# Bins, slots and message slots compared tile by tile with a scalar; turned probabilities read from PSUM

## The edit

The bins, the slots and the message slots are compared in four VectorE instructions a quad, each with the number of its tile's edge as a scalar per partition, where one instruction compared two broadcast operands for all four tiles. The bins are compared with the float32 column instead of the bf16 one. The transposed probabilities get one PSUM tile a group and are read from there when messages are weighed; the SBUF tile `probs`, ScalarE's copy to it and its semaphore go, and TensorE itself waits until the last use of the PSUM tile has been read. (The list of semaphore names, which loses `probs_set`, is left out below.)

```diff
@@ -629,9 +629,9 @@
 
 def bins_hot(dve, sh, cols, to, it, d, k):
 
-    return dve.tensor_tensor(to, sh.bins_b[:, None, :].to_broadcast([P, QUAD, HALVES]),
-                             cols.bin_b[:, quad_tiles(it, d, k), None].to_broadcast([P, QUAD, HALVES]),
-                             ALU.is_equal)
+    for u in range(QUAD):
+        ins = dve.tensor_scalar(to[:, u], sh.bins_b[:], cols.bin[:, quad_tile(it, d, k, u)], None, ALU.is_equal)
+    return ins
 
 
 def stage_places(nc, sh, cols, x, x_win):
...
@@ -1334,10 +1334,10 @@
                 if k % 2 == 0:
                     wait(dve, slots_in[k // 2], it.after(d, 16))
                 wait(dve, slot_summed[k], it.before(d))
-                u = k % 2 * QUAD
-                dve.tensor_tensor(slot_hot[:, k], sh.iota[:, None, :].to_broadcast([P, QUAD, P]),
-                                  slots[:, k // 2, u:u + QUAD, D + 1:D + 2].to_broadcast([P, QUAD, P]),
-                                  ALU.is_equal).then_inc(slot_hot_set[k], 1)
+                for u in range(QUAD):
+                    ins = dve.tensor_scalar(slot_hot[:, k, u], sh.iota[:], slots[:, k // 2, k % 2 * QUAD + u, D + 1:D + 2],
+                                            None, ALU.is_equal)
+                ins.then_inc(slot_hot_set[k], 1)
 
             def slot_add_low(it, k, low):
                 wait(dve, slot_summed[k], it.after())
...
@@ -1707,12 +1707,11 @@
         totals = sc.sb("totals", [P, WIDTH])
         inverse = sc.sb("inverse", [P, P])
         prob_t = sc.sb("prob_t", [P, P])
-        probs = sc.sb("probs", [P, 2, CHUNKS, HEADS])
 
         kv_ps = [sc.ps(f"kv_ps{i}", (P, QUAD, 2 * D)) for i in range(2)]
         turn_ps = sc.ps("turn_ps", (P, 3 * P))
         mask_ps = sc.ps("mask_ps", (P, 2, WIDTH))
-        back_ps = sc.ps("back_ps", (P, P))
+        back_ps = [sc.ps(f"back_ps{i}", (P, CHUNKS, HEADS)) for i in range(2)]
 
         ready, numbered, issued = (sc.sem(n) for n in ("ready", "numbered", "issued"))
         (idx_set, gathered, rel_in, win_in, curv_in, hot_set, expanded, vd_out, prod_set, dot_set, score_set, weighed,
...
@@ -1830,8 +1828,8 @@
 
             def turn_back(it, d, g):
                 wait(pe, prob_set[g], it.after(d))
-                wait(pe, *freed(probs_set, g, 1, it, d))
-                pe.transpose(back_ps[:], prob_t[:], sh.ident[:]).then_inc(back_turned[g], 1)
+                wait(pe, weighed[4 * g + 3], it.before(d))
+                pe.transpose(back_ps[g][:].rearrange("p t h -> p (t h)"), prob_t[:], sh.ident[:]).then_inc(back_turned[g], 1)
 
             def turns(it):
                 for k in range(OCT):
...
@@ -1878,11 +1876,6 @@
                 wait(act, shift_set[g], it.after(d))
                 wait(act, *freed(prob_set, g, 1, it, d))
                 act.activation(weight[:, 0:WIDTH - 1], shifted[:, 0:WIDTH - 1], ACT.Exp).then_inc(exped[g], 1)
-
-            def probs_out(it, d, g):
-                wait(act, back_turned[g], it.after(d))
-                wait(act, weighed[4 * g + 3], it.before(d))
-                act.activation(probs[:, g].rearrange("p t h -> p (t h)"), back_ps[:], ACT.Copy).then_inc(probs_set[g], 1)
 
             act.wait_ge(ready, 3)
 
...
@@ -1900,8 +1893,6 @@
                         at_group(it, g, rows_out, -1)
                     if k % 4 == 2:
                         at_group(it, g, exps, -1)
-                    if k % 4 == 3:
-                        at_group(it, g, probs_out, -1)
             run_octs(act, turns, counts=(-1, 1, 2))
 
         @block.vector
...
@@ -1947,12 +1938,12 @@
 
             def weigh(it, d, k):
                 g, u = k // 4, k % 4
-                wait(dve, probs_set[g], it.after(d))
+                wait(dve, back_turned[g], it.after(d))
                 wait(dve, vd_out[k], it.after(d))
                 wait(dve, *freed(stored, k, 4, it, d, 16))
                 dve.tensor_tensor(message[:, k % 4].rearrange("p u (h c) -> p u h c", c=HEAD_D),
                                   vd[:, k].rearrange("p u (h c) -> p u h c", c=HEAD_D),
-                                  probs[:, g, u * QUAD:(u + 1) * QUAD, :, None].to_broadcast([P, QUAD, HEADS, HEAD_D]),
+                                  back_ps[g][:, u * QUAD:(u + 1) * QUAD, :, None].to_broadcast([P, QUAD, HEADS, HEAD_D]),
                                   ALU.mult).then_inc(weighed[k], 1)
 
             last = WIDTH - 1
...
@@ -2224,9 +2215,10 @@
 
             def spread(it, d, k):
                 wait(dve, summed[k], it.before(d))
-                dve.tensor_tensor(hot[:, k], sh.iota[:, None, :].to_broadcast([P, QUAD, P]),
-                                  sh.slot_low[:, quad_tiles(it, d, k), None].to_broadcast([P, QUAD, P]),
-                                  ALU.is_equal).then_inc(hot_set[k], 1)
+                for u in range(QUAD):
+                    ins = dve.tensor_scalar(hot[:, k, u], sh.iota[:], sh.slot_low[:, quad_tile(it, d, k, u)], None,
+                                            ALU.is_equal)
+                ins.then_inc(hot_set[k], 1)
 
             def add(it, k, low, high):
                 wait(dve, summed[k], it.after())
```

More of the change, by code:

```diff
@@ L1723, in stage_attention @@
         (keep_in, masks_set, head_set, tail_set, turned,
-         rows_set, peak_set, peaks_set, shift_set, exped, total_set, totals_set, inverted, prob_set, back_turned,
-         probs_set) = (sc.sem_each(n, 2) for n in (
+         rows_set, peak_set, peaks_set, shift_set, exped, total_set, totals_set, inverted, prob_set, back_turned) = (sc.sem_each(n, 2) for n in (
              "keep_in", "masks_set", "head_set",
              "tail_set", "turned", "rows_set", "peak_set", "peaks_set", "shift_set", "exped", "total_set",
-             "totals_set", "inverted", "prob_set", "back_turned", "probs_set"))
+             "totals_set", "inverted", "prob_set", "back_turned"))
         block = sc.enter_context(nc.Block())
```

## The computation

```python
agg_s2d = _mean_aggregate(x[src], dst, n)
agg_d2s = _mean_aggregate(x[dst], src, n)
x = _layernorm(x + x @ W_self + b_self + 0.5 * (agg_s2d @ W_s2d + b_s2d) + 0.5 * (agg_d2s @ W_d2s + b_d2s))
...
scores = jnp.einsum('ehd,ehd->eh', q[src], k[tgt]) / np.sqrt(HD) + (curv @ Wc + bc)
smax = jax.ops.segment_max(scores, tgt, num_segments=num_nodes)
p = jnp.exp(scores - smax[tgt])
probs = p / jax.ops.segment_sum(p, tgt, num_segments=num_nodes)[tgt]
messages = (probs[:, :, None] * v[tgt]).reshape(scores.shape[0], -1)
out = jnp.zeros_like(x).at[src].add(messages)
```

## The kernel as it stood

| what | before |
|---|---|
| median of 3 runs | 8884.81 us (8878.91 to 8885.27) |
| profiled execution, its own time | 8897.04 us |
| its span | 8893.6 us |
| GpSimd busy | 6595.4 us (74%) |
| VectorE busy | 5220.4 us (59%) |
| TensorE matmuls busy | 5698.4 us (64%) |
| ScalarE busy | 1935.8 us (22%) |
| bins compared (L632), 128x784 bf16 | 416 of 969 ns |
| slots compared (L1338), 128x512 f32 | 416 of 695 ns |
| message slots compared (L2227), 128x512 f32 | 416 of 688 ns |
| messages weighed (L1953), 128x512 f32 | 416 of 685 ns |
| rows of bins picked (L950), 128x196 f32 | 1,664 of 420 ns |
| targets compared with the lane (L933, L1923), 128x512 f32<-bf16 | 416 of 515 ns, 416 of 510 ns |
| normalisation's tensor_scalar (L193), 128x128 f32 | 98 each of 350 to 426 ns |
| probabilities copied from PSUM (L1885) | 0.27 us at 6002.96 us |

### Its profile

The page is one execution under the profiler, slowest core; times in us unless marked ns, Lnnn a source line. Parts: engine busy times, 40 slices in busy tenths (PEclk is TensorE's granted clock), DMA queues, the critical chain, the costliest instruction groups (busy, mean ns, idle before and its releaser), DMA issues. The chain is left out here.

```text
span 8893.6 us, 133168 instructions
## 1 busy us (share of the span) xinstructions
PE 5698.4 (64%) x28447; PEld 4741.2 (53%) x28448; DVE 5220.4 (59%) x15352; ACT 1935.8 (22%) x6350; POOL 6595.4 (74%) x6669
## 2 busy tenths in 40 slices
PE   5877788888556666766765555555553555555555
PEld 4666666666455555555544344434443455555555
DVE  8777777777634444444447767777674344444443
ACT  0111111111145555555521111111110011111111
POOL 3777777777677777777757777777776777777776
PEclk6777777777678888888877877778775565656665
DMA  6444444444344444444446666666663222222221
GB/s 143 125 125 127 127 126 126 125 127 126 101 109 128 126 126 128 128 128 125 127 114 157 158 156 156 155 158 157 157 156 82 56 58 58 58 58 58 58 58 51
DMA packets 1162030, 1028.13 MB, mean 116 GB/s; under 512 B 292755, under 2 KB 1002087, under 8 KB 1161975
## 3 DMA queue, kind: packets, MB, share of 16 engines
q1 hardware_dynamic: 948983, 587.50, 25.9%
q0 software_dynamic: 212992, 440.04, 18.5%
HBM read 751.47 MB, written 275.46 MB: 115 GB/s over the span
## 5 line engine op out<-in xcount | busy, mean ns | idle before, releaser
L862 POOL DMA_INDIRECT slot_tab<-p_rows,p_slot_idx x1664 | 1737.8, 1044 | 523.5 <-issue 434.7
L1792 POOL DMA_INDIRECT b_qs<-q_tab,b_gat_idx x1664 | 1637.7, 984 | 512.1 <-issue 448.0
L1161 POOL DMA_INDIRECT a_xs<-x,a_gat_idx x1664 | 1614.6, 970 | 534.7 <-issue 487.6
L2110 POOL DMA_INDIRECT d_rows<-messages,d_idx x1664 | 1600.3, 962 | 532.0 <-issue 476.0
L2131 PE MATMUL d_sum_ps<-d_rows,d_hot 128*128 128x128 f32 x3328 | 765.2, 404 | 855.8 <-issue 579.9
L1810 PE MATMUL b_kv_ps<-b_win,b_hot_t 128*128 128x256 f32 x3328 | 1101.6, 500 | 145.0 <-DVE b_hot_t L1923 135.7
L2131 PEld LDWEIGHTS d_sum_ps<-d_rows,d_hot 128*128 128x128 f32 x3328 | 678.0, 302 | 934.7 <-issue 636.2
L1810 PEld LDWEIGHTS b_kv_ps<-b_win,b_hot_t 128*128 128x128 f32 x3328 | 843.9, 262 | 354.8 <-DVE b_hot_t L1923 159.3
L1181 PE MATMUL a_sum_ps<-a_xs,a_hot 128*128 128x132 f32 x3328 | 610.3, 340 | 494.6 <-issue 455.9
L1181 PEld LDWEIGHTS a_sum_ps<-a_xs,a_hot 128*128 128x128 f32 x3328 | 540.2, 243 | 589.0 <-issue 523.8
L1338 DVE TENSOR_TENSOR a_slot_hot<-bins,a_slots 128x512 f32<-128x512 f32 x416 | 289.1, 695 | 777.6 <-DMA a_slots<-slot_tab 427.4
(11 more groups left out here) (248 smaller groups left out, 9837.2 us busy)
## 6 DMA issues: line engine op xcount, KB each, us to landing
a_slots<-slot_tab SPq DMA_DIRECT2D x208, 528.0 KB
p_attr_t<-edge_attr SPq DMA_DIRECT2D x416, 256.0 KB, 2.8
messages<-b_message SPq DMA_DIRECT2D x416, 256.0 KB, 2.5
p_rel<-rel_rows SPq DMA_DIRECT2D x416, 128.0 KB, 3.5
b_rel<-rel_rows SPq DMA_DIRECT2D x416, 128.0 KB, 4.0
b_win<-kv_win SPq DMA_DIRECT2D x416, 128.0 KB, 3.9
slot_tab<-p_rows,p_slot_idx POOLq DMA_INDIRECT x1664
a_xs<-x,a_gat_idx POOLq DMA_INDIRECT x1664
```

What stands on the lines that cost most here:

```text
L862: pool.indirect_dma_start(sh.slot_tab, bass.IndirectOffsetOnAxis(ap=slot_idx[:, k, u:u + 1], axis=0), rows[:, k, u, :], None).then_inc(sca ...
L1161: pool.indirect_dma_start(xs[:, k, u, 0:D], None, x, bass.IndirectOffsetOnAxis(ap=gat_idx[:, k, u:u + 1], axis=0)).then_inc(gathered[k], 16)
L1792: pool.indirect_dma_start(qs[:, k % 4, u, :], None, sh.q_tab, bass.IndirectOffsetOnAxis(ap=gat_idx[:, k % 4, u:u + 1], axis=0)).then_inc(g ...
L2110: pool.indirect_dma_start(rows[:, k, u, :], None, sh.messages, bass.IndirectOffsetOnAxis(ap=idx[:, k, u:u + 1], axis=0)).then_inc(gathered ...
```

## Measured

The kernel now needs 2.3% less time.

The changed kernel takes 8682.49 us (median of 4 runs, 8681.03 to 8685.14) beside 8885.04 us of the kernel before on the same chip (4 runs): a ratio of 0.9772, 95% interval 0.9755 to 0.9789, or 202.6 us less. Its profiled execution took 8685.14 us, with a span of 8681.0 us.

What follows compares the result with a forecast made beforehand. GpSimd's issue of indirect transfers was taken to bound all four edge stages. Savings of 78, 34, 27 and 15 us, less about 15 brought back, made 139, rounded to 125: 8760 us, range 8680 to 8875.

Steps and rivals of the forecast that it cites:

- What bounds the kernel: All four edge stages: GpSimd's issue of 1,664 indirect transfers each bounds them; VectorE's saved time buys nothing directly.
- How an issue is lengthened: Issues starting inside a long VectorE operation on SBUF operands, beyond 0.95 us: the rest of that operation less about 0.13 us.
- The weighing's share: Third stage, weighing of messages: 60% of 57 us of excess, or 34 us, gone when one operand comes from PSUM.
- The bins' share: First stage, bin comparison of 0.97 us: about half of 156 us of excess, or 78 us, by length squared.
- The two slot comparisons: Second and fourth stages, slot and message slot comparisons of 0.69 us: some 27 and 15 us of excess.
- What the short comparisons bring back: Four comparisons of perhaps 0.12 to 0.2 us in place of one long one: about 15 us of waiting returns.
- The feared case: Short comparisons back to back hold GpSimd as one operation up to 1.4 us: about 8940 us; slower by over 0.2%, 0.09.
- The sum: Whole kernel: all terms together 139 us less, rounded to 125 as the phases are not random, giving 8760 us.
- ScalarE's copy: Third stage, copy of the probabilities to SBUF, 0.27 us per group: off the path when it goes.

## Looking back

### Why the prediction came out as it did

The main cause of the 202.6 us is that GpSimd, which bounds all four edge stages by issuing 6,656 indirect transfers one after another, no longer waits inside those issues for long VectorE operations that read both operands from SBUF. It was busy 210.8 us less (6595.4 to 6384.6 us), and its idle time stayed the same. Some 15 us of that has no shown cause: an undisturbed issue was 2 to 3 ns shorter in the profile after, over 6,656 issues. With all long operations left as long as before, but one operand of three of them moved to PSUM, the kernel took 8692.8 us beside 8896.0, a ratio of 0.9774 against the change's 0.9772. Below, an operation "holds" the time by which issues with it in flight 130 ns after their start took longer than 947 ns.

- **What bounds the kernel.** Said: GpSimd's issues bound every stage and VectorE's own time buys nothing. Right: VectorE works 110 us longer after the change and the kernel is 2.3% faster. Cutting the bin comparison in four two-operand ones cost VectorE 90 us more and still made the kernel 75 us faster (8820.5 beside 8896.0).
- **How an issue is lengthened.** Said: one that starts while VectorE is inside a long operation on SBUF operands waits for its end, less about 0.13 us. Right for the long ones: an issue 0.25 us into a 0.97 us bin comparison took 1.55 us, and 0.96 us at the same place once the row of bins lay in PSUM.
- **The weighing's share.** Said: 34 us, by reading the probabilities from PSUM. Measured: the third stage's issues took 49 us less in the change, and 52 us less with that part alone and the ScalarE copy kept (the kernel then took 48 us less). The mechanism was right and the term a third too small: the weighing was given 60% of the stage's excess and held 51.5 of 62 us, counted from 947 ns.
- **The bins' share.** Said: 78 us, half of the first stage's excess. Measured: the stage lost 99 us in the change, and 109 us with the comparison left as long and its row of bins put in PSUM, as float32. This is the term that failed most; the comparison itself held 111.5 us. The excess of 156 us was counted from 0.95 us, while an undisturbed issue of this stage takes 0.96, so some 17 us of it was no wait at all. The rest was split by the square of each operation's length, which gives short ones too much. The four 0.42 us operations that pick rows of bins held 27.5 us (some 6 of them only because this stage's undisturbed issue is longer than 947 ns), where lengths squared gave them some 58 (0.71 of the 1.91 us squared, of 156 us). One reason is that a wait is what is left less 0.13 us, so that it goes with the square of the length less 0.13 us. By itself that would still give the picks 56 us (0.29 x 0.29 / 2.5 x 1,664), an estimate from the lengths and the period of 1.25 us. The other is that a pick begun less than 0.1 us before an issue's start did not hold it (2 ns, median of 104), while one begun 0.1 to 0.2 us before did (107 ns, median of 125).
- **The two slot comparisons.** Said: 27 and 15 us. Measured: 37 and 25 us. The excess was counted from 0.95 us, while undisturbed issues there take 0.943 to 0.947; over 1,664 issues each of these nanoseconds is 1.7 us. And nearly all of it was these comparisons' doing: they held 40.1 and 25.2 us.
- **What the short comparisons bring back.** Said: about 15 us. Measured: 12.8 us (5.2, 4.8 and 2.8 by stage), though they take 0.28 to 0.31 us by the list of groups and not the 0.12 to 0.2 that was said; back to back they follow each other every 0.2 us or so (four in 0.8 to 1.1 us). No row stood behind 0.12 to 0.2 us. The feared case, in which four in a row hold GpSimd as one, did not come: it gets in between them. With a short bin comparison in flight no issue took more than 105 ns beyond 947.
- **The sum.** Said: 139 us, then cut to 125 because the phases are not random. Measured: 202.6. The cut had no row behind it and went the wrong way. The time lay within the stated range only just, 2.5 us above its lower end.
- **ScalarE's copy.** Said: off the path. Right: kept, it cost nothing that can be seen (the third stage's issues took 953 ns with it and 955 without).

### What to carry to other kernels

Where GpSimd issues indirect transfers without a pause, look at the longest VectorE operations with both operands in SBUF, even if VectorE has time to spare: each costs about the square of its length less 0.13 us, over twice the issue period, per occurrence (for 0.97 us: 0.84 x 0.84 / 2.5 = 0.28 us, 416 times 117 us, measured 111.5). This is an estimate for operations that meet issues at random: it was right for two operations here, and for the rest up to about twice too large. Put one operand in PSUM, or cut the operation, before looking at VectorE's busy time. The sign to look for in a profile is an issue group whose mean lies above its commonest length: 1044 ns here, where most took 0.96 us.

### What the runs showed of the hardware that was not expected

- What counts is what runs when the issue starts. In the second stage, a 0.69 us slot comparison begun 40 to 100 ns before an issue's start held 24 of 26 issues, by 0.47 to 0.52 us. One begun less than 40 ns before it held none of 15, and the 57 begun within 130 ns after it left their issue at its length in the median. Likewise a bin comparison begun 300 to 400 ns after the start added 2 ns (median of 72), while one begun 200 to 100 ns before it added 659 ns.
- For one and the same comparison the wait depends on where the second operand lies: with both operands in SBUF the 969 ns bin comparison held the issues of its stage for 111.5 us, and with one in PSUM for nothing measurable (issues that start within it took 961 ns).
- Two full operands in SBUF are not the only case. The comparison of targets with the lane reads one, of bf16, and one number per partition, and writes 128x512 float32 in about 0.5 us. Begun 200 to 100 ns before an issue's start it added 202 ns in the first stage before (median of 26) and 228 ns in the third stage after (43). Begun 100 to 0 ns before, it added 2 ns (35) in the first stage. Some 29 us of such waits are left in the changed kernel (18.1 and 11.2 us). What sets this operation apart was not tried.
- The estimate by a random meeting, 52 us for each of the three 0.69 us operations (0.56 x 0.56 / 2.5 x 416), holds for the weighing (51.5 us) and not for the slots (40.1) and message slots (25.2). These begin at preferred moments of the issue period: in the fourth stage 171 of the 416 began 200 to 400 ns after an issue's start, where they do no harm. The same slot comparison, unchanged, held 44.5 to 50.7 us in three kernels that differed from this one in another stage, so meetings alone move a stage by some 10 us. A shift in when such an operation starts would by itself move the time; that was not tried.
